# Audio tower kernel: first stage of batch 0 by tiles, moments from unnormalised sums, new weight layout and order

### Which function is being tuned?

```python
# token stage: every second token of segments of 128
xs = x.reshape(B, -1, 128, D)[:, :, ::2, :]                 # (16, 6, 64, 192)
attn = softmax(einsum('bnqd,bnkd->bnqk', xs, xs) / sqrt(D))
h = einsum('bnqk,bnkd->bnqd', attn, xs).reshape(B, -1, D)   # (16, 384, 192)
# attention: 12 heads of 16; softmax of q over channels, of k over tokens
y = (h - mean(h)) / sqrt(var(h) + 1e-5)
q, k, v = y @ Wq.T + bq, y @ Wk.T + bk, y @ Wv.T + bv
kv = einsum('bhnd,bhne->bhde', softmax(k, -2), v) / sqrt(16)
h = h + einsum('bhnd,bhde->bhne', softmax(q, -1), kv) @ Wp.T + bp
# tree of 21 nodes, 11 levels, one path per token, gelu of the logits
h = h + tree(layernorm(h), W_in, W_out)
```

### What does the change do?

The scores of batch 0 get a bank per tile, and maximum, exponential, transpose and copy go tile by tile. The subtraction of the maximum is gone: the exponential takes the negated and scaled maximum as its bias. Mean and variance are taken from the unnormalised sums in PSUM, with epsilon scaled by the squared sum of exponentials. The second weight half (64 rows) is loaded once and rounded into two places; the bias comes as two rows. Loads and all engines' instructions are in a new order; 15 products on zeros stand ahead of the first query product instead of 20.

```diff
@@ loads, SyncE
-            sp.dma_start(x_ch[0][:, 0, :, :], x_ch_in[0, :, 0]).then_inc(x_ch_first_loaded, 16)
-            sp.dma_start(x_ch[0][:, 1:NT, :, :], x_ch_in[0, :, 1:NT]).then_inc(x_ch_loaded[0], 16)
-            sp.dma_start(x_ch[1][:, :, :, :], x_ch_in[1]).then_inc(x_ch_loaded[1], 16)
+            for t in range(NT):
+                sp.dma_start(x_ch[0][:, t, :, :], x_ch_in[0, :, t]).then_inc(x_ch_tile_loaded[t], 16)
+            sp.dma_start(bias_raw[bias_rows, :], bias_in).then_inc(bias_loaded, 16)
             sp.dma_start(x_tok[0][:, :, 0:D], x_tok_in[0]).then_inc(x_tok_loaded[0], 16)
-            sp.dma_start(w_raw[:, 0, :], w_qkv_in[:, 0, :]).then_inc(w_a_loaded, 16)
-            sp.dma_start(rest_raw[:, :], w_rest_in).then_inc(rest_loaded, 16)
-            sp.dma_start(w_raw[:, 1, :], w_qkv_in[:, 1, :]).then_inc(w_b_loaded, 16)
+            sp.dma_start(x_ch[1][:, :, :, :], x_ch_in[1]).then_inc(x_ch_loaded, 16)
+            sp.dma_start(w_a_raw[:, :], w_a_in).then_inc(w_a_loaded, 16)
+            sp.dma_start(w_b_raw[:, :], w_b_in).then_inc(w_b_loaded, 16)
             sp.dma_start(x_tok[1][:, :, 0:D], x_tok_in[1]).then_inc(x_tok_loaded[1], 16)
...
@@ ScalarE
-                nc.scalar.activation(seg_p[b][:, :, :], seg_p[b][:, :, :], ACT.Exp, scale=SCALE).then_inc(seg_exp_done, 1)
+                nc.scalar.activation(seg_p[b][:, t, :], s_ps(b, slice(t, t + 1))[:, 0, :], ACT.Exp,
+                                     bias=s_bias[b][:, t:t + 1], scale=SCALE).then_inc(seg_exp_done, 1)
...
+            def round_second_weights(s):
+                if s == 0:
+                    act.wait_ge(w_b_loaded, 16)
+                nc.scalar.activation(w_hi[half(s), 1, :], w_b_raw[:, :], ACT.Copy).then_inc(w_high_b_done, 1)
...
-            exponentials(0)
-            round_weights(0)
-            blocks(0)
-            round_rest()
-            tokens(0, 0)
-            exponentials(1)
-            tokens(0, 1)
-            tokens(0, 2)
-            blocks(1)
-            round_weights(1)
-            project_router()
-            tokens(1, 0)
+            exponentials(0, 0)
+            exponentials(0, 1)
+            blocks(0, 0)
+            exponentials(0, 2)
+            blocks(0, 1)
+            blocks(0, 2)
+            tokens(0, 0)
+            tokens(0, 1)
+            tokens(0, 2)
+            round_first_weights()
+            exponentials(1, 0)
+            exponentials(1, 1)
+            exponentials(1, 2)
+            round_second_weights(0)
             round_first(0, 0)
             round_second(0, 0)
-            tokens(1, 1)
+            blocks(1, 0)
             repeat_second(0, 0)
             round_first(0, 1)
+            round_second_weights(1)
             round_second(0, 1)
...
@@ VectorE
-                nc.vector.tensor_reduce(s_max[b][:, :], s_ps(b), AX.X, ALU.max).then_inc(s_max_done, 1)
+                nc.vector.tensor_reduce(s_neg[b][:, tiles], s_ps(b, tiles), AX.X, ALU.max, negate=True).then_inc(s_neg_done, 1)
...
+                nc.vector.tensor_scalar(s_bias[b][:, tiles], s_neg[b][:, tiles], SCALE, None, ALU.mult).then_inc(s_bias_done, 1)
...
-                nc.vector.bn_stats(stats1[b][:, t, :], h[b][:, t, :]).then_inc(stats1_done, 1)
+                nc.vector.bn_stats(stats1[b][:, t, :], bank(H_BANKS[b][t])[:, 0:D]).then_inc(stats1_done, 1)
...
+                z = bank(H_BANKS[b][t])[:, D:D + 1]
+                nc.vector.tensor_scalar(seg_eps[b][:, t:t + 1], z, z, EPS, ALU.mult, ALU.mult).then_inc(seg_eps_done, 1)
...
-                nc.vector.tensor_scalar(var1[b][:, t:t + 1], moments1[b][:, t, 1:2], EPS, None, ALU.add).then_inc(var1_done, 1)
+                nc.vector.tensor_tensor(var1[b][:, t:t + 1], moments1[b][:, t, 1:2], seg_eps[b][:, t:t + 1], ALU.add).then_inc(var1_done, 1)
...
+                nc.vector.tensor_tensor(std1[b][:, :], std1[b][:, :], seg_rz[b][:, :], ALU.mult).then_inc(std1_done, 1)
...
@@ GpSimd
-            second_weights_low()
+            bias_high_low()
             first_deviations(0, 0)
+            build_mask()
             first_deviations(0, 1)
             first_deviations(0, 2)
+            second_weights_low()
             first_deviations(1, 0)
...
@@ TensorE, waits and order
             def queries_and_values(b, t):
                 if b == 0 and t == 0:
-                    pe.wait_ge(w_high_done, 2)
+                    pe.wait_ge(w_high_a_done, 1)
+                    pe.wait_ge(w_high_b_done, 2)
                     pe.wait_ge(w_low_a_done, 1)
                     pe.wait_ge(w_low_b_done, 1)
+                    pe.wait_ge(bias_low_done, 1)
...
-            keep_warm(COEF_BANKS[0], 2)
-            transpose_exponentials(1)
-            project_router()
-            keep_warm(COEF_BANKS[0], 4)
+            keep_warm(FILLER_BANK, 4)
+            transpose_tile(0)
+            keep_warm(FILLER_BANK, 1)
+            transpose_exponentials(1, 0)
+            keep_warm(FILLER_BANK, 2)
+            transpose_tile(1)
+            transpose_tile(2)
             segment_values(1, 0)
             segment_values(1, 1)
-            transpose_tile(0)
+            project_router()
+            queries_and_values(0, 0)
             segment_values(1, 2)
-            transpose_tile(1)
-            transpose_tile(2)
-            queries_and_values(0, 0)
+            keys(0, 0)
             queries_and_values(0, 1)
             queries_and_values(0, 2)
             transpose_chunk(0)
             transpose_chunk(1)
-            keys(0, 0)
+            transpose_keys(0, 0)
             keys(0, 1)
             keys(1, 0)
+            keys(1, 1)
             queries_and_values(1, 0)
...
```

More of the change, by code:

```diff
@@ L12 @@
 A0 = 128
-BIAS_LOW = 96
+BIAS_ROWS = 2
 BANK = 512
@@ L137, in audio_tower_kernel, with score_parts_before, s_ps, seg_pt_ps @@
         FFN_BANKS = OUT_BANKS
[L139 to L143, removed]
+        SCORE_PARTS = ([slice(t, t + 1) for t in range(NT)], [slice(0, NT)])
+        def score_parts_before(b, part):
+            return sum(len(SCORE_PARTS[i]) for i in range(b)) + part
+        def s_ps(b, tiles):
+            return bank(S_BANKS[b][tiles.start])[:, tiles.start * SEGTOK:tiles.stop * SEGTOK].rearrange("p (t k) -> p t k", k=SEGTOK)
+        def seg_pt_ps(b, tiles):
+            if b == 0:
+                return bank(H_BANKS[0][tiles.start])[0:SEGTOK, BANK - P:BANK].rearrange("p (t q) -> p t q", q=P)
+            return bank(H_BANKS[1][1])[0:SEGTOK, 0:NT * P].rearrange("p (t q) -> p t q", q=P)
         def yt_ps(b, c, part):
@@ L282, in _, with build_mask @@
[L282 to L283 removed]
+            def build_mask():
+                nc.gpsimd.memset(head_mask[:, :], float(HD) ** -0.5).then_inc(mask_step, 1)
+                pool.wait_ge(mask_step, 1)
+                heads = head_mask[:, :].rearrange("p (g c) -> p g c", c=HD)
+                nc.gpsimd.affine_select(out=heads, in_=heads, compare_op=ALU.is_ge, fill=0.0, base=0,
+                                        pattern=[[-HD, GH], [0, HD]], channel_multiplier=1).then_inc(mask_step, 1)
+                pool.wait_ge(mask_step, 2)
+                nc.gpsimd.affine_select(out=heads, in_=heads, compare_op=ALU.is_ge, fill=0.0, base=HD - 1,
+                                        pattern=[[HD, GH], [0, HD]], channel_multiplier=-1).then_inc(mask_built, 1)
+                pool.wait_ge(mask_built, 1)
@@ L338, in _, with exponentials, blocks, round_first_weights @@
         def _(act):
-            def exponentials(b):
-                act.wait_ge(s_shifted, b + 1)
-                nc.scalar.activation(seg_p[b][:, :, :], seg_p[b][:, :, :], ACT.Exp, scale=SCALE).then_inc(seg_exp_done, 1)
-            def blocks(b):
+            def exponentials(b, t):
+                act.wait_ge(s_bias_done, score_parts_before(b, 0 if b else t) + 1)
+                nc.scalar.activation(seg_p[b][:, t, :], s_ps(b, slice(t, t + 1))[:, 0, :], ACT.Exp,
+                                     bias=s_bias[b][:, t:t + 1], scale=SCALE).then_inc(seg_exp_done, 1)
+            def blocks(b, part):
+                tiles = SCORE_PARTS[b][part]
                 act.wait_ge(seg_pt_cleared, b + 1)
-                act.wait_ge(seg_pt_done, b + 1)
+                act.wait_ge(seg_pt_done, score_parts_before(b, part) + 1)
                 for s in range(2):
[L348 to L359, removed]
+                    nc.scalar.activation(seg_pt[b][half(s), tiles, half(s)], seg_pt_ps(b, tiles)[:, :, half(s)], ACT.Copy).then_inc(seg_pt_copied, 1)
+            def round_first_weights():
+                act.wait_ge(w_a_loaded, 16)
+                nc.scalar.activation(w_hi[:, 0, :], w_a_raw[:, :], ACT.Copy).then_inc(w_high_a_done, 1)
+            def round_second_weights(s):
+                if s == 0:
+                    act.wait_ge(w_b_loaded, 16)
+                nc.scalar.activation(w_hi[half(s), 1, :], w_b_raw[:, :], ACT.Copy).then_inc(w_high_b_done, 1)
             def mix_bias(b):
@@ new lines, in _ @@
+            first_statistics(0, 0)
```

(58 more changed lines are left out.)

284 lines of the change are left out of this document (152 added, 132 removed).

### What does the profiler show before the change?

The page is one execution under the profiler, slowest core; times in us unless marked ns, Lnnn a source line. Parts: engine busy times, 40 slices in busy tenths (PEclk is TensorE's granted clock), DMA queues, the critical chain, the costliest instruction groups (busy, mean ns, idle before and its releaser), DMA issues.

```text
span 49.5 us, 1147 instructions; the slowest of 8 cores (47.8 to 49.5 us)
## 1 busy us (share of the span) xinstructions
PE 42.0 (85%) x266; PEld 31.0 (63%) x266; DVE 31.6 (64%) x130; ACT 24.0 (49%) x67; POOL 14.9 (30%) x40
## 2 busy tenths in 40 slices
PE   0899959609999967999999999999999999959800
PEld 0343436219586726698999999999997953326400
DVE  0600460075584299999999959269978999837520
ACT  1900020394839499005989897999152023274000
POOL 1788400005639003540000700000701697830000
PEclk9999999995559999999999999999999999998555
DMA  0297999998000000000000000000000000000353
GB/s 0 56 202 161 232 294 263 259 301 253 25 0 0 0 7 13 7 0 0 0 0 0 0 0 0 0 13 0 0 0 7 0 0 7 0 0 0 136 207 134
DMA packets 2502, 3.19 MB, mean 64 GB/s; under 512 B 240, under 2 KB 1792, under 8 KB 2496
## 3 DMA queue, kind: packets, MB, share of 16 engines
q1 hardware_dynamic: 2464, 3.10, 22.3%
q0 software_dynamic: 32, 0.02, 0.8%
HBM read 2.53 MB, written 0.59 MB: 63 GB/s over the span
## 4 chain that ended last, share of the span: by engine, by line
PE 53%; DMA 13%; issue 10%; POOL 6%; DVE 4%; SPq 4%; ACT 3%; POOLq 0%; DVEq 0%; ACTq 0%
PE psum L874 13%; DMA w_raw<-w_qkv_dram 13%; PE psum L856 7%; PE psum L815 5%; PE psum L921 5%; PE psum L891 4%; PE psum L946 3%; PE psum L899 3%; PE psum L940 3%; PE psum L909 3%; POOL rstd L319 2%; PE psum L881 2%; PE psum L830 2%; PE psum L804 2%; DVE result L652 1%
## 5 line engine op out<-in xcount | busy, mean ns | idle before, releaser
L946 PE MATMUL psum<-warm 128*128 128x512 bf16 x32 | 10.0, 436 | 1.4 <-DVE warm L489 1.4
L874 PE MATMUL psum<-w_hi,yt 128*128 128x416 f32 x18 | 5.7, 369 | 0.4 <-DVE yt L556 0.4
L231 POOL TENSOR_TENSOR q_norm<-q_exp,q_rsum 128x288 f32<-128x288 f32 x2 | 1.9, 956 | 12.0 <-DVE q_rsum L579 12.0
L946 PEld LDWEIGHTS psum<-warm 128*128 128x128 bf16 x32 | 3.0, 107 | 3.9 <-issue 2.1
L921 PE MATMUL psum<-mix,q_ch 97*128 97x224 f32 (+1 forms) x24 | 5.1, 356 | 0.0
L314 POOL TENSOR_TENSOR rstd<-var,minus_half 128x1 f32<-128x1 f32 x6 | 3.2, 543 | 5.5 <-DVE var L537 5.4
L815 PE MATMUL psum<-x_tok,seg_pt 128*128 128x193 f32 x12 | 3.4, 418 | 1.5 <-ACT seg_pt L348 1.5
L921 PEld LDWEIGHTS psum<-mix,q_ch 97*128 97x128 f32 (+1 forms) x24 | 4.3, 189 | 0.3 <-issue 0.3
L874 PE MATMUL psum<-w_lo,yt 128*128 128x416 f32 x12 | 4.2, 352 | 0.0
L874 PEld LDWEIGHTS psum<-w_hi,yt 128*128 128x128 f32 x18 | 3.4, 187 | 1.2 <-issue 1.2
L815 PEld LDWEIGHTS psum<-x_tok,seg_pt 128*128 128x128 f32 x12 | 2.6, 237 | 2.2 <-issue 2.0
(11 more groups left out here) (101 smaller groups left out, 98.2 us busy)
## 6 DMA issues: line engine op xcount, KB each, us to landing
w_raw<-w_qkv_dram SPq DMA_DIRECT2D x2, 304.0 KB, 5.9
x_tok<-x_tok_dram SPq DMA_DIRECT2D x2, 288.0 KB, 5.9
rest_raw<-w_rest_dram SPq DMA_DIRECT2D x1, 304.0 KB, 6.3
x_ch<-x_ch_dram SPq DMA_DIRECT2D x1, 288.0 KB, 4.9
out<-result SPq DMA_DIRECT2D x1, 288.0 KB, 2.3
x_ch<-x_ch_dram SPq DMA_DIRECT2D x1, 192.0 KB, 2.6
out<-result SPq DMA_DIRECT2D x1, 192.0 KB, 1.9
wp_ext<-wp_t_dram SPq DMA_DIRECT2D x1, 168.0 KB, 6.3
```

The source lines that it names most:

```text
L231: return vec.tensor_tensor(by_head(q_norm[b][:, :, half_heads]), by_head(q_exp[b][:, :, half_heads]), q_rsum[b][:, :, g * GH:(g + 1) * GH] ...
L874: last = nc.tensor.matmul(qv_ps(b, t), yt[b][:, c, t * P:(t + 1) * P], w[:, a, 0:QVR], start=(i == 0), stop=(i == len(passes) - 1))
L946: nc.tensor.matmul(bank(free_bank)[:, 0:wide * P].rearrange("p (r c) -> p r c", c=P), still, still.unsqueeze(1).to_broadcast([P, wide, P]) ...
```

### How long did it take before?

| | |
|---|---|
| time, median of 3 runs | 51.48 us (51.21 to 52.08) |
| profiled execution, its time | 51.03 us |
| its span on the slowest core | 49.5 us (cores 47.8 to 49.5) |
| busy: PE, DVE, ACT, POOL | 42.0, 31.6, 24.0, 14.9 us |
| PE, busy tenths in 40 slices | 0899959609999967999999999999999999959800 |
| PEclk, granted clock in tenths | 9999999999995559999999999999999999998555 |
| chain that ended last, by engine | PE 53%, DMA 13%, issue 10%, POOL 6%, DVE 4% |
| products on zeros, L946 | 32, 10.0 us |

### What happened to the run time?

Run time went up by 3.2%.

The kernel after takes 53.01 us (median of 4, 52.78 to 53.06) against 51.78 us of the kernel before beside it (51.21 to 52.19); the ratio is 1.032, 95% interval 1.025 to 1.039. The forecast was 48.5 us, with a range to 50.5.

The account below looks back on a forecast made before the run. The prediction took TensorE to bound the kernel from the first query and value product at 18.85 us on; 51.48 - 4.0 (earlier start) + 0.4 (moved segment product) + 0.6 (waiting) gave 48.5 us, range 46.9 to 50.5.

Parts of the forecast that it names:

- The weights leave batch 0's path: Start of the kernel: batch 0's first stage no longer stands behind the first weights' load and rounding, and is finished ahead of them.
- The first weights are rounded at 9.4 us: ScalarE, first weight half: nearly the same bytes stand ahead of its load, so it was estimated at 9.4 us again.
- The first query product starts at 14.8 us, 4.0 us sooner: TensorE, first query and value product: ScalarE's order sets its start, about 14.8 us with hand-overs, against 18.85.
- 5.4 were reckoned: First weights to first query product: from 9.4 us, 5.0 us of ScalarE's work to 14.4, about 14.8 with hand-overs.
- the sum: ScalarE's weight roundings, exponentials, transpose roundings, batch 1's blocks and second copy: 9.4 + 5.0 = 14.4 us, about 14.8 with hand-overs.
- A sooner query product makes a sooner end, less 1.0 us given back: From the first query product on: 4.0 us gained, less 0.4 for batch 1's last segment product and 0.6 of TensorE waiting.
- VectorE is full in the dense part and gets batch 1's statistics there: VectorE, busy 4.64 of 4.70 us in a dense stretch, also gets batch 1's statistics; 0.6 us of TensorE waiting allowed.
- The strongest rival: Batch 1's normalised rows some 3 us late, granted clock at 0.55 in the dense part: 51.8 us; within 2% had chance 0.11.
- The order at the end changes little: End of the kernel: its new order was expected to change little and got no term in the forecast time.

### Why was the prediction wrong?

The change made the kernel 3% slower, 53.01 against 51.78 us, for two reasons. The larger, as far as the times can be compared: with 15 products on zeros ahead of the first query product instead of 20, 8 of them before 9 us instead of 12 or 13, some cores run TensorE at half pace (products on zeros of 512 columns at one per 0.42 us instead of 0.22) until 14 to 17 us, and the slowest core sets the time. In the traced execution these are four of the eight cores, and the slowest of them starts its first query product 2.9 us behind the quickest core; in the three other executions the slowest core's span is as long (51.2 to 51.4 us). Seven more products on zeros before 9 us brought all eight cores to the full pace and the kernel to 51.70 us; the kernel before with seven fewer rose from 50.83 to 53.09 us. The smaller: what TensorE, ScalarE and VectorE must do ahead of batch 1's last normalised row grew, so that row, after which attention follows by 11.2 to 11.4 us, comes later instead of sooner. With the pace mended the kernel was still 2.2% above before; with work or waits taken from all three engines as well, 1.0%. What the last 1.0% comes from was not found.

Point by point:

- *The weights leave batch 0's path.* Right: batch 0's first segment product starts 3 us sooner, at 7.5 to 8.4 instead of 10.9 to 11.2 us.
- *The first weights are rounded at 9.4 us, when they land, batch 0 being done.* Wrong twice. They land at 10.3 to 12.1 us, since their load is issued at 4.7 to 5.1 us instead of 3.1, behind two more loads; the forecast counted the bytes ahead of it and not the issues. And ScalarE is free of batch 0's scaled rows only at 10.8 to 12.9 us. The rounding starts at 10.8 us on the quickest core (4) and at 12.65 on the slowest (2).
- *The first query product starts at 14.8 us, 4.0 us sooner.* This is the step that failed most: it starts at 16.4 to 19.3 us, against 17.3 to 18.9, so the 4.0 us came to 1.0 on the quickest core and to nothing on the slowest. On the quickest core, at full pace, 1.4 of the 1.6 us that are missing lie in the late start of the rounding; from there to the query product it is 5.6 us where 5.4 were reckoned. On the slowest it is 6.6 us, at half pace, for which the sum had no term. TensorE's own work between, two segment products of batch 1 and the router's product (1.7 us), did not hold the query product up: with it put ahead of them it still started at 17.0 to 17.9 us, waiting for ScalarE, and the time rose to 55.63 us.
- *A sooner query product makes a sooner end, less 1.0 us given back.* Wrong as a mechanism too. On core 4 after, the query product starts at 16.4 us, 1.0 us ahead of the soonest of before (17.3), and attention starts at 32.7 us, 0.5 us behind the soonest of before (32.2). From query to attention the traces show 14.9 us before and 16.3 to 16.5 us after: 1.5 us given back, where I allowed 1.0. Attention follows batch 1's last row, not batch 0's first query product: where other edits moved the one against the other, attention kept its 11.2 to 11.4 us from the row, but for the edit that also put a key exponential later (12.3 us).
- *VectorE is full in the dense part and gets batch 1's statistics there.* The right place to look, mis-sized. VectorE's work from 3 us to batch 1's last row, on core 0, before and after (length first, VectorE in the third column of busy times, ScalarE in the fourth):

```profile
3.00:21.75 18.75, 16.42 (x116) 10.46 (x115) 10.42 (x47) 8.16 (x26) 7.09 (x20) 1.00 0.51 129
```

```profile
3.00:22.13 19.13, 15.56 (x116) 10.60 (x114) 12.89 (x60) 10.81 (x38) 11.01 (x22) 1.00 0.51 101
```

  VectorE has 13 more instructions and 2.5 us more to do ahead of that row, ScalarE 12 and 2.7 us. On VectorE these are six epsilon scalings, the tile-wise maxima, rows read from PSUM, and batch 0's first query shift and first key maximum, which now stand ahead of the rows. GpSimd has 3.9 us more, mostly for the high and low parts of the bias rows (1.8 and 1.5 us); no run relieved it. Dropping the epsilon scalings alone gave 51.54 us, dropping ScalarE's second weight copy alone 51.60, against 51.70: within noise. Dropping both and putting batch 1's third segment product sooner on TensorE gave 51.10 us and the old 6.3 us from batch 1's first segment product to its last row, from 6.8. Which of the three counts is not separated.
- *The strongest rival: late rows of batch 1, and fewer products on zeros lowering the granted clock in the dense part, 51.8 us.* Late rows and fewer products on zeros are the two reasons, but neither worked as it says; its time was 1.2 us short, and a loss of over 2% had a chance of 5%. The rows came late, by 0.7 us on the quickest core and 2.1 on the slowest against before. The clock did not fall where I put it, from 22 us on: it reads 1.00 from 22 to 36 us on all eight cores. The larger loss lay in the first stage, where TensorE had little to do and seemed not to matter; but segment products, transposes and scores of 0.2 to 0.4 us each stand in a chain with the other engines there, and at half pace they take longer: the 24 score products of batch 1 took 1.60 us on the slowest core and 0.94 on the quickest.
- *The order at the end changes little.* Right: put back, the time stayed (53.16 us).

One limit: the kernel after was timed on another chip than its variants, and the kernel before differed between the two (51.78, 50.83 us). By absolute times the pace is worth 1.3 us, by ratios 1.0% (1.032 to 1.022), which would make it the smaller of the two reasons; the variants on the same chip that kept the thin products, 53.16 and 53.44 us against 51.70, speak for the larger. Not tried: the change's single parts put back one by one into the kernel before.

### What carries over to other kernels?

Count the products that keep TensorE at its full pace as part of the kernel: a change that thins them has to be judged by the slowest core, with the duration of one known product read core by core. When two batches share the engines, a head start of the first is worth only what the last row of the second gains; find the event that the dense part follows at a constant distance (here 11.2 to 11.4 us after batch 1's last normalised row) and sum the work of every in-order queue up to it, not of one. If relieving a queue brings nothing, relieve its neighbours together before it is called innocent, and then each of them alone. Count the issues ahead of a load, not only the bytes: nearly the same bytes stood ahead of the first weights, and they still landed about 2 us later, behind two more issues.

### What did the hardware show besides?

On cores 2, 3, 5 and 6 of the kernel after the granted clock of the profile read 1.00 in the whole stretch in which TensorE's products on zeros ran at 1.2 GHz; only their duration (0.63 against 0.38 us each) tells it. On core 7 the same duration came with a granted clock of 0.50.

The bias rows, 2 partitions of 608 elements, take GpSimd 1.47 us, as the 128 partitions of the kernel before did (1.467). A small VectorE operation that starts just after it stands until it ends; core 5 of the kernel after, then core 4, where VectorE was first:

```profile
7.95 1.46 POOL L306 TENSOR_TENSOR w_lo<-bias_raw,bias_hi 2x608 fp32r<-2x608 f32 x1
7.98 1.54 DVE L542 TENSOR_SCALAR w_in_c<-w_in,w_in_mean 32x192 f32<-32x192 f32 x1
```

```profile
7.36 0.31 DVE L542 TENSOR_SCALAR w_in_c<-w_in,w_in_mean 32x192 f32<-32x192 f32 x1
7.56 1.47 POOL L306 TENSOR_TENSOR w_lo<-bias_raw,bias_hi 2x608 fp32r<-2x608 f32 x1
```

The Trainium skill ("GPSIMD Engine Reference", Specifications) says that GpSimd shares its SBUF interfaces with VectorE, and that VectorE instructions with two SBUF inputs or in a mode of two ports contend for them; 0.31 against 1.54 us agrees with it, if this operation is of that kind, which no run shows. What this costs the kernel was not measured by itself.

The normalised row read from PSUM takes VectorE 469 ns in the median of six (core 0), where it took 377 from SBUF, for the same 128x192 elements. The Trainium skill ("VectorE: DVE Perf Modes", Why PSUM operands drop a tier) holds 32-bit operands in PSUM to the single rate; the trace agrees in direction.

```profile
L585 DVE TENSOR_SCALAR y<-psum,moments,rstd x6: 446/469/477, 12.0 to 21.6; 128x192 f32<-128x192 f32 x6
```
